# Graph convolution with batch norm: the margin folded earlier, most batch-norm statistics aggregated ahead, and the first load of indices split

## What was changed

Three parts. The load of the first 512 indices becomes two transfers with semaphores of their own: the 128 of chunk 0, then the 384 of chunks 1 to 3. The last fold of the margin moves from after the last chunk to the tenth of the last 23 chunks. The statistics of all tiles but the last are aggregated into one mean and variance per half, written as two groups with half of the counts each, beside the last tile's statistics; the batch norm aggregates these 12 values instead of 150. The counts are set near the start by two memsets.

```diff
-                sp.dma_start(staged[:, 0, :], src[0:PART * P].rearrange("(k e) -> e k", e=P)).then_inc(first_staged, 16)
+                sp.dma_start(staged[:, 0, 0:1], src[0:P].rearrange("(k e) -> e k", e=P)).then_inc(chunk_0_staged, 16)
+                sp.dma_start(staged[:, 0, 1:PART],
+                             src[P:PART * P].rearrange("(k e) -> e k", e=P)).then_inc(first_staged, 16)
...
+            pool.wait_ge(chunk_0_staged, 16)
+            gather(0, staged[:, 0, 0:1], gathered[0])
             pool.wait_ge(first_staged, 16)
-            gather_part(0, PART)
+            for k in range(1, PART):
+                gather(k, staged[:, 0, k:k + 1], gathered[k])
...
+            for n in range(BN_PIECES):
+                dve.memset(bn_parts[:, :, 3 * n], float((NODES - P + n) // BN_PIECES)).then_inc(before_packed, 1)
             then(dve.memset(z[:, TILES - 1, :], 0.0))
...
-            def batch_norm(h):
+            def batch_norm(h, measured):
 
                 dve.wait_ge(tail, bn_step(h, 1))
-                dve.bn_aggr(bn[:, h, :], stats[:, h, PAD_TILES:, :].rearrange("p t s -> p (t s)")).then_inc(tail, 1)
+                dve.bn_aggr(bn[:, h, :], measured).then_inc(tail, 1)
...
                     add_window(c, k, places[k])
-
-                fold_margin(PHASES, CHUNKS)
+                    if k == LAST_AT - 1:
+                        fold_margin(PHASES, c + 1)
+
                 for o in range(HALVES):
-                    for slot in (TILES, TILES + 1):
-                        dve.wait_ge(agg_copied[o], slot + 1)
-                        last = measure(o, slot, slot * P, P)
-                    last.then_inc(tail, 1)
+                    dve.wait_ge(agg_copied[o], TILES + 1)
+                    measure(o, TILES, TILES * P, P).then_inc(before_measured, 1)
+                for o in range(HALVES):
+                    dve.wait_ge(before_measured, o + 1)
+                    dve.bn_aggr(bn_before[:, o, :], stats[:, o, PAD_TILES:TILES + 1, :].rearrange("p t s -> p (t s)")
+                                ).then_inc(before_aggregated, 1)
+                dve.wait_ge(before_aggregated, HALVES)
+                dve.tensor_copy(bn_parts[:, :, 1:3 * BN_PIECES:3],
+                                bn_before[:, :, 0:1].to_broadcast([P, HALVES, BN_PIECES])).then_inc(before_packed, 1)
+                dve.tensor_tensor(bn_parts[:, :, 2:3 * BN_PIECES:3],
+                                  bn_before[:, :, 1:2].to_broadcast([P, HALVES, BN_PIECES]),
+                                  bn_parts[:, :, 0:3 * BN_PIECES:3], ALU.mult).then_inc(before_packed, 1)
+                for o in range(HALVES):
+                    dve.wait_ge(agg_copied[o], TILES + 2)
+                    dve.bn_stats(bn_parts[:, o, 3 * BN_PIECES:], agg_t[:, o, (TILES + 1) * P:(TILES + 2) * P]
+                                 ).then_inc(tail, 1)
                     if o == 0:
-                        batch_norm(0)
+                        dve.wait_ge(before_packed, BN_PIECES + 2)
+                    batch_norm(o, bn_parts[:, o, :])
...
                 pe.wait_ge(margin_folded, PHASES + 1)
+                pe.wait_ge(window_added, CHUNKS + SUM_SLOTS)
                 project((TILES - 1) % RING_TILES * P, range(STEPS),
                         [(agg_copied[o], PHASES + 3) for o in range(HALVES)], projected)
```

More of the change, by code:

```diff
@@ L61 @@
 BN_STEPS = 4
+BN_PIECES = 2
 GROUP = 5
@@ L113, in build @@
         bn = sb("bn", [P, HALVES, 2])
+        bn_before = sb("bn_before", [P, HALVES, 2])
+        bn_parts = sb("bn_parts", [P, HALVES, 3 * BN_PIECES + 6])
         bn_sd = sb("bn_sd", [P, HALVES])
@@ L150, in build @@
         part_started = sem("part_started")
+        chunk_0_staged = sem("chunk_0_staged")
         first_staged = sem("first_staged")
@@ L172, in build @@
         g_projected, g_agg = sem("g_projected"), sem("g_agg")
+        before_measured, before_aggregated = sem("before_measured"), sem("before_aggregated")
+        before_packed = sem("before_packed")
         tail = sem("tail")
@@ L354, in copy_agg @@
                 act.activation(agg_t[:, o, bass.ds(column, count)], proj[:, o, 0:count], ACT.Copy).then_inc(done, 1)
+            act.wait_ge(chunk_0_staged, 16)
             act.wait_ge(first_staged, 16)
@@ L635, in _ @@
                     measure(o, PAD_TILES, NODE_0, P - SHIFT).then_inc(tail, 1)
-                    if o == 0:
-                        batch_norm(0)
-            batch_norm(1)
+                    batch_norm(o, stats[:, o, PAD_TILES:, :].rearrange("p t s -> p (t s)"))
             dve.sem_inc(z_ready, ROW_SLOTS)
```

## The program it belongs to

```python
# x: 3125 x 256; 50,000 edges sorted by dst; 8 relations; all float32
all_h = jnp.einsum('ni,rio->nro', h, weight)     # weight: 8 x 256 x 256
msg = all_h[src, rel]
agg = jax.ops.segment_sum(msg, dst, num_segments=h.shape[0])
mean = jnp.mean(agg, axis=0)
var = jnp.mean(jnp.square(agg - mean), axis=0)
out = (agg - mean) * jax.lax.rsqrt(var + BN_EPS) * gamma + beta
x = _layernorm(x + out, axis=-1)
```

## Where the time went without the edit

| what | value |
|---|---|
| median of 3 runs | 535.91 us (533.74 to 536.58) |
| profiled execution: its time, its span | 536.59 us, 534.8 us |
| PE busy | 450.0 us (84%) |
| POOL busy | 380.1 us (71%) |
| DVE busy | 311.3 us (58%) |
| indirect gathers on POOL (L284) | x391, mean 949 ns, 371.1 us busy |

### Its profile

One profiled execution on the slowest core, in us unless ns is written; L12 is line 12 of the kernel. 1 busy time (PEld: TensorE's weight loads), 2 busy tenths in 40 slices (PEclk: granted clock), 3 DMA queues, 4 the chain that ended last, 5 costly groups with the idle time before them and its releaser, 6 DMA issues.

```text
span 534.8 us, 12108 instructions
## 1 busy us (share of the span) xinstructions
PE 450.0 (84%) x3338; PEld 412.6 (77%) x3338; DVE 311.3 (58%) x1009; ACT 100.3 (19%) x210; POOL 380.1 (71%) x410
## 2 busy tenths in 40 slices
PE   2888988988988988988988988988988988988873
PEld 1888977887887877877887877877877887978762
DVE  7566665555655555565555555565564555555476
ACT  6022022021022022022022022022021022020155
POOL 6777777777777777777777777777777777777122
PEclk9999899989989999999989999999998989999988
DMA  8495333333333333333333333333333333333006
GB/s 247 119 297 153 102 104 108 104 102 108 104 102 108 105 102 106 107 101 106 108 101 105 107 101 105 108 103 103 108 103 103 108 103 103 109 106 105 7 15 228
DMA packets 29544, 60.48 MB, mean 113 GB/s; under 512 B 7552, under 2 KB 17036, under 8 KB 29532
## 3 DMA queue, kind: packets, MB, share of 16 engines
q0 software_dynamic: 18768, 51.23, 33.1%
q1 hardware_dynamic: 10350, 8.90, 5.2%
q10 hardware_dynamic: 414, 0.20, 0.1%
HBM read 57.10 MB, written 3.20 MB: 113 GB/s over the span
## 4 chain that ended last, share of the span: by engine, by line
POOL 40%; issue 24%; PE 23%; DVE 7%; DVEq 3%; ACT 1%; DMA 1%; POOLq 1%; ACTq 0%
POOL rows L284 40%; PE sums L749 11%; PE proj L718 10%; DVEq L562 2%; DVE ring L540 1%; DVE ln_stats L652 1%; ACT z L442 1%; DMA rows<-in_x,staged 1%; DVE ring L551 1%; DVE ring L553 1%; DVE z L647 1%; DVE select L534 0%; DVEq L551 0%; POOLq L322 0%; PE proj L827 0%
## 5 line engine op out<-in xcount | busy, mean ns | idle before, releaser
L284 POOL DMA_INDIRECT rows<-in_x,staged x391 | 371.1, 949 | 121.0 <-issue 115.4
L749 PE MATMUL sums<-select,rows 128*128 128x128 f32 x1564 | 268.3, 296 | 63.4 <-DVE select L534 31.9
L749 PEld LDWEIGHTS sums<-select,rows 128*128 128x128 f32 x1564 | 214.5, 199 | 97.0 <-issue 49.0
L540 DVE TENSOR_TENSOR ring<-ring,sums 128x256 f32 x391 | 165.0, 422 | 158.3 <-PE sums L749 154.5
L718 PE MATMUL proj<-ring,w_sb 128*128 (+1 forms) x1664 | 251.2, 282 | 0.7 <-DVE ring L553 0.7
L718 PEld LDWEIGHTS proj<-ring,w_sb 128*128 128x128 f32 x1664 | 222.8, 199 | 0.9 <-DVE ring L553 0.9
L534 DVE TENSOR_SCALAR select<-lattice,key 128x128 f32<-128x128 f32 x391 | 120.3, 308 | 9.2 <-DVE ring L553 5.9
L351 ACT ACTIVATE staged<-source 128x4 int32 (+1 forms) x97 | 19.7, 205 | 344.6 <-PE sums L749 344.4
L398 ACT ACTIVATE ring<-zeros 128x2048 f32 x23 | 43.9, 1910 | 0.0
L551 DVE TENSOR_TENSOR ring<-ring (+1 forms) x24 | 10.2, 427 | 39.4 <-issue 39.4
L354 ACT ACTIVATE agg_t<-proj 128x128 f32 (+1 forms) x52 | 14.4, 277 | 69.2 <-PE proj L718 69.2
(11 more groups left out here) (78 smaller groups left out, 71.1 us busy)
## 6 DMA issues: line engine op xcount, KB each, us to landing
rows<-in_x,staged POOLq DMA_INDIRECT x391, 2.8
z<-in_x SPq DMA_DIRECT2D x1, 3072.0 KB
w_sb<-in_L_gnn_weight SPq DMA_DIRECT2D x1, 2048.0 KB
out<-z SPq DMA_DIRECT2D x3, 640.0 KB
out<-z SPq DMA_DIRECT2D x1, 512.0 KB
out<-z SPq DMA_DIRECT2D x1, 384.0 KB
out<-z SPq DMA_DIRECT2D x1, 256.0 KB
src_rows<-in_src ACTq DMA_DIRECT2D x1, 192.0 KB
```

Source lines behind the costliest of these rows:

```text
L284: pool.indirect_dma_start(out=rows[0:edges, slot, :], out_offset=None, in_=x[:, :], in_offset=bass.IndirectOffsetOnAxis(ap=indices, axis=0 ...
L540: dve.tensor_tensor(ring[:, :, :, bass.ds(at, WINDOW)], ring[:, :, :, bass.ds(at, WINDOW)], sums[:, k % SUM_SLOTS, 0:DIM].rearrange("p (h ...
L749: last = pe.matmul(sums[:, k % SUM_SLOTS, h * P:(h + 1) * P], rows[:, k, h * P:(h + 1) * P], select[:, k % SEL_SLOTS, :, :].rearrange("p r ...
```

## On the chip

Change in run time: -0.35%.

The changed kernel takes 534.42 us (median of 8 runs, 533.06 to 535.33) against 536.13 us for the kernel before beside it: a ratio of 0.9965, 95% interval 0.9951 to 0.9979, or 1.9 us (1.1 to 2.6); the two medians lie 1.7 us apart.

The account below looks back on a forecast made before the run. GpSimd's gathers were taken to bound the kernel from first chunk to last. Start 0.8, fold 0.7 and statistics 0.65 us sum to 2.15 us, taking 535.91 to 533.7 us, range 532.2 to 535.3 us.

Parts of the forecast that it names:

- The start: First gather, released by a quarter of the index values: estimated 0.8 us earlier, and the last gather gains the same.
- The fold: Ahead of TensorE's last projection: with the margin's fold already done, 0.7 us of idle time go.
- The statistics: Second half's batch norm: aggregating twelve values takes about 0.18 us instead of 0.83 us, so 0.65 us go.
- the first half's gain: First half's batch norm: its aggregate gains as much as the second half's, in parallel, and adds nothing to the end.
- The other side: Gather stream: 391 gathers each 7 ns longer cost 2.7 us, more than the whole gain, giving 536.5 us.

## Looking back

### Why the prediction was right in its time, and where its steps missed

The time was forecast at 533.7 us within 532.2 to 535.3, as the sum of three cuts of 2.15 us on one path (535.91 less 2.15 is 533.76). Measured were 534.42 us and 1.9 us less; when the changed kernel was timed again, 533.72 us and 2.9 us less. The main cause is that sum: three pieces of the one path that sets the end got shorter, by 0.64, 0.78 and 0.56 us in the traces, 1.98 us together. That the time came so near is in part luck: the two timings of the changed kernel differ by 1.0 us, half of the gain.

**The start: right in kind, a little large.** The gathers were said to bound the kernel from first to last, so that what the first gains the last one gains; 0.8 us were put down for it, an estimate from the 3.27 us by which the gather came behind the issue of the 512 values (4.01 less 0.74), as no load of 128 values had been timed. The first gather begins at 3.37 us instead of 4.01 us, 0.64 us earlier; over the traces in which nothing else holds it back it begins at 3.34 to 3.44 us with the split, and at 4.01 and 4.17 us without it. That it carries through is shown by two runs: with the first gather of the changed kernel held back by another 4.41 us the kernel took 538.03 us, 3.9 us more than the changed kernel (5.0 us by its second timing); and with the first load split in the kernel before and nothing else changed the ratio to the kernel before was 0.9978 (0.9967 to 0.9988), a gain of 0.6 to 1.8 us. Taking the split out of the changed kernel left 0.9964 (0.9951 to 0.9976), which by itself shows no loss; its interval and that of the whole change overlap too far to see 0.64 us.

**The fold: right.** The idle time ahead of the last projection was to go, about 0.7 us. From the last window's add to the projection's end it was 8.26 us and is 7.48 us, 0.78 us less; with the fold alone put back behind the last chunk it was 8.26 us again, though the time of that kernel, 534.34 us, can't be told from that of the changed one. In mid-stretch the fold cost nothing that shows: TensorE's chunks around it stayed 1.11 to 1.12 us apart.

**The statistics: near in size, wrong in what carries it.** The aggregate was to fall from 0.83 us to about 0.18 us, the second half's path to gain 0.65 us, and the first half's gain to add nothing to the end. The aggregate takes 0.21 us, 0.62 us less, and the stretch from the projection's end to the second half's shift went from 2.81 to 2.25 us, 0.56 us less. The step that failed is the first half's. Its affine step runs on GpSimd in four pieces of 0.87 to 0.99 us, while the second half's scale, a product of two columns on VectorE, comes along. The first half's own product, with GpSimd idle, took 0.16 us. In nine of the ten traces (of the two kernels and the variants) the second half's took 0.33 to 0.72 us and ended within 0.01 us of a piece's end: 509.10 us beside 509.09 before, 506.32 beside 506.31 after, 506.70 beside 506.69 with the last piece shortened. In the tenth it began 0.07 us before the last piece ended and took 0.16 us. The reciprocal just ahead of it, with one input, took its 0.16 us in the middle of a piece (505.70 to 505.86 us in a piece from 505.35 to 506.22 us, with the first half's aggregate long again). The Trainium skill, "SBUF — State Buffer", section "Who interferes with whom", says that a VectorE instruction with two SBUF inputs and a GpSimd instruction that reads SBUF share an interface and that the second to issue waits for the first to finish; these traces agree, with ends that lie within 0.01 us of each other.

So the moment at which the first half starts GpSimd decides how long the second half's product is held. In the kernel before and after alike the product ended with GpSimd's last piece. What reached the second half's shift is therefore the 0.56 us by which GpSimd began earlier (0.86 us ahead of the last projection's end before, 1.42 us after), and not the 0.62 us that the second half's own aggregate lost. Done to one half alone it is another sum: with the second half's aggregate long again the stretch was 2.33 us, only 0.08 us more, as the hold fell away; with the first half's long again it was 1.95 us, 0.3 us less than with both short, as the product then met the end of a piece sooner. By these single traces the second half's short aggregate is worth 0.86 us alone (2.81 less 1.95) and only 0.56 us together with the first half's.

**The other side: the pace of the gathers.** The feared way to a slower kernel was that each of 391 gathers takes 7 ns longer. The pace does differ between executions, by less: leaving out the gaps over 1.27 us, the mean from one gather to the next was 1.2496 us in the trace after and 1.2499 us before, but 1.2531 and 1.2538 us with the fold undone and with the late first gather; the other six traces have 1.2496 to 1.2511 us, the second one of the changed kernel 1.2511 us. Over 390 gaps, 4 ns are 1.6 us, about the size of the whole change. What sets the pace of an execution stays open.

### What to carry to other kernels

Where one engine's stream runs without a wait from start to end, price a change by when the stream's first member begins, and don't take a chain of waits that names another engine (here TensorE, for 61% of the span) as proof against it. Small serial steps behind the last transfer add up and are best read as intervals between two events in the trace: from the last window's add to the second half's shift they came out alike to 0.02 us in traces with the same code there, where whole times scattered by over a microsecond. Before calling a branch harmless because another ends later, look whether it keeps an engine busy that the later one must wait for.

### What the runs showed that I had not expected

TensorE's granted clock falls behind the batch norm in some executions and not in others, of the very same kernel. Busy time in windows (us, then PE, PEld, DVE, ACT and POOL busy with counts, granted clock, DMA share, GB/s) of the changed kernel:

```profile
500.00:505.00 5.00, 4.18 (x38) 3.99 (x36) 1.60 (x8) 1.66 (x4) 2.23 (x3) 1.00 0.03 7
505.00:510.00 5.00, 2.86 (x11) 2.71 (x12) 2.14 (x8) 2.58 (x5) 3.05 (x4) 0.66 0.03 7
```

And of its second trace:

```profile
500.00:505.00 5.00, 4.47 (x41) 4.28 (x39) 1.35 (x7) 1.66 (x4) 1.94 (x3) 1.00 0.04 7
505.00:510.00 5.00, 2.56 (x19) 2.46 (x20) 3.12 (x11) 2.58 (x5) 3.35 (x4) 1.00 0.02 7
```

In both, TensorE had been idle for 2.96 us when the additions of x began. In the first the clock then fell to half (1.2 instead of 2.4 GHz) for a while, a group of four of the additions' matmuls took 1.06 us instead of 0.61 us, and from the second half's shift to the end of the span it took 25.27 us; in the second trace 23.97 us. Of ten traces seven show the fall, with 25.08 to 25.60 us for that stretch, and three do not, with 23.87 to 23.97 us. The trace before and the first one after both have it, so it isn't part of the difference between these two told above. What share of the other timed runs has it isn't known, so it is not shown that it is alike for the two kernels; at about 1.4 us it could move a measured difference by nearly as much as the change. These runs don't show what decides it.
